# One kernel for a linear-attention layer gated by a quantized FFN: normalized input made during the FFN, and a final stage with fewer operations and ten ring slots

## The diff under test

The 16 chunks of transposed x are normalized at FFN steps 8, 11, ..., 53 instead of the last four steps: through one buffer (`XC_O`), with both parts put into a second one (`XD_O`) and kept in DRAM (`xn_sc`). At the end of the FFN one load of 2 MB for each token block brings them into `RX`, after that block's last `y_mm`. While a chunk is normalized, VectorE also adds twice the chunk to z, so that the last stage's gate is silu(0.5 z): one ScalarE operation, with no statistics, no subtraction on GpSimd and no two operations on VectorE. The ring of that stage has ten slots instead of six. The rows of x for all token blocks have own places and are loaded at the start; the first two dequantizations come ahead of the first block of h, and half of the low parts of h are made by VectorE instead of GpSimd.

```diff
-XC_O = [16384, 17408, 15360]
-NXC = 3
...
-NEX = 6
+XC_O = 6144
+XD_O = 7168
+XR_O = 15360
+XN0 = 8
+XSTEP = 3
+
+NEX = 10
...
+    xn_sc = dram("xn_sc", [NTB, 4, P, 2048], BF16, kind="Internal")
...
         @block.sync
             def load_x_rows(b):
                 for tt in range(4):
-                    if b >= 2:
-                        sync.wait_ge(thd, [8, 24][b - 2])
                     r = 4 * b + tt
-                    sync.dma_start(out=rw(RT_O[b == 1][tt], 1024),
-                                   in_=x_in[r * P:(r + 1) * P, :]
-                                   ).then_inc(xnl[4 * (b == 1) + tt], 16)
+                    sync.dma_start(out=rt(b, tt), in_=x_in[r * P:(r + 1) * P, :]
+                                   ).then_inc(xnl[r], 16)
...
+            def keep_xc(m):
+                tb, q4 = divmod(m, 4)
+                sync.wait_ge(rlo, m + 1)
+                sync.dma_start(out=xn_sc[tb, q4], in_=WB[:, 2 * XD_O:2 * XD_O + 2048]
+                               ).then_inc(xst, 16)
...
             load_x_rows(1)
-            load_dq(2)
-            load_dq(3)
             load_x_rows(2)
             load_x_rows(3)
-            for dc in range(4, 4 * NFB):
+            for dc in range(2, 4 * NFB):
                 load_dq(dc)
+                m, r = divmod(dc - 6 - XN0 + 3, XSTEP)
+                if r == 0 and 0 <= m <= 16:
+                    if m >= 1:
+                        keep_xc(m - 1)
+                    if m < 16:
+                        load_xc(m)
...
+            for tb in range(NTB):
+                sync.wait_ge(ymm, 2 * (LASTN + tb + 1))
+                sync.dma_start(
+                    out=XB[:, 8192 * tb:8192 * tb + 8192].rearrange("r (q w) -> r q w", q=4),
+                    in_=xn_sc[tb].rearrange("q r w -> r q w")).then_inc(xrd[tb], 16)
+                if tb in (1, 2):
+                    load_chunk(tb + 1)
...
         @block.gpsimd
             for dc in range(4, 4 * NFB):
                 dq_lo(dc)
-            for tb in range(NTB):
-                for q4 in range(4):
-                    x_sub(4 * tb + q4)
-                if tb in (1, 2):
-                    split_lo(2 * tb - 2)
-                    split_lo(2 * tb - 1)
+                m, r = divmod(dc - 4 - XN0, XSTEP)
+                if r == 0 and 0 <= m < 16:
+                    x_sub(m)
+            for ci in range(4):
+                split_lo(ci)
...
-            for e in range(4):
-                e_sub(e)
             for e in range(32):
                 e_add(e)
-                if e + 4 < 32:
-                    e_sub(e + 4)
...
         @block.vector
             def x_mul(m):
...
                 vector.tensor_tensor(t, t, a, ALU.mult).then_inc(rmu, 1)
+                vector.drain()
+
+                z = rh(4096 * tb + 1024 * q4, 1024)
+                vector.scalar_tensor_tensor(z, rw(XC_O, 1024), 2.0, z, ALU.mult, ALU.add)
+                vector.drain()
...
-            def e_pre(e):
...
-                vector.tensor_tensor(g, g, rw(MW_O[tb % 2] + 512, 512), ALU.mult
-                                     ).then_inc(emu, 1)
-                vector.drain()
-                vector.scalar_tensor_tensor(g, ex(e, 512), 0.5, g, ALU.mult, ALU.add
-                                            ).then_inc(epr, 1)
-
             def e_mul(e):
                 vector.wait_ge(gsi, e + 1)
                 vector.wait_ge(wod, e + 1)
-                vector.tensor_tensor(ex(e, 512), bank(e % 2), rw(G_O + 512 * (e % 4), 512),
-                                     ALU.mult).then_inc(gmu, 1)
+                vector.tensor_tensor(ex(e, 512), bank(e % 2), ex(e, 512), ALU.mult
+                                     ).then_inc(gmu, 1)
...
                 for j in range(4):
-                    if last:
-                        x_mul(4 * tb + j)
                     if n >= 1:
                         z_add(n - 1, 2 * j)
                         z_add(n - 1, 2 * j + 1)
-                    if last:
-                        x_lo(4 * tb + j)
+                    if xc and j == 1:
+                        x_mul(m)
+                    if xc and j == 3:
+                        x_lo(m)
...
         @block.scalar
             def e_silu(e):
-                scalar.wait_ge(epr, e + 1)
-                g = rw(G_O + 512 * (e % 4), 512)
-                scalar.activation(g, g, AF.Silu).then_inc(gsi, 1)
+
+                scalar.wait_ge(exl[e % NEX], 32 * (e // NEX + 1))
+                scalar.activation(ex(e, 512), ex(e, 512), AF.Silu, scale=0.5).then_inc(gsi, 1)
```

More of the change, by code:

```diff
@@ L51 @@
 DQ_O = [16384, 4096]
-RT_O = [[6144, 7168, 15360, 18432], [8192, 9216, 10240, 11264]]
+RT_O = [6144, 7168, 15360, 18432]
 HT_O = 12288
-XC_O = [16384, 17408, 15360]
-NXC = 3
-MR_O = [18432, 3072]
-MW_O = [16384, 17408]
-G_O = 6144
-NEX = 6
+XC_O = 6144
[4 more added lines that the diff above has]
+NEX = 10
 CHUNKS = [("q", 0, 0), ("k", 0, 0), ("v", 0, 0), ("v", 0, 1)]
@@ L195, in ex, with rt @@
                 return rh(12288 + 1024 * i + o, n)
-            return rw(4096 + 1024 * (i - 4) + o, n)
+            return rw([4096, 5120, 6144, 7168, 0, 2048][i - 4] + o, n)
+        def rt(b, tt):
+            if b == 1:
+                return rw(RT_O[tt], 1024)
+            return rh([0, None, 4096, 8192][b] + 1024 * tt, 1024)
         def st(j):
@@ L204, in build_nc @@
         ldc = sem("ldc")
-        xnl = [sem("xnl%d" % i) for i in range(8)]
+        xnl = [sem("xnl%d" % i) for i in range(16)]
         wsl = [sem("wsl%d" % i) for i in range(2)]
@@ L217, in build_nc @@
         nhi = sem("nhi")
-        nfr = sem("nfr")
-        mrl = [sem("mrl%d" % i) for i in range(2)]
-        xcl = [sem("xcl%d" % i) for i in range(NXC)]
+        nfr = [sem("nfr%d" % i) for i in range(2)]
+        xcl = sem("xcl")
+        xrl = sem("xrl")
         rsb = sem("rsb")
@@ L224, in build_nc @@
         rlo = sem("rlo")
+        xst = sem("xst")
+        xrd = [sem("xrd%d" % i) for i in range(NTB)]
         zsp = [sem("zsp%d" % i) for i in range(NTB)]
@@ L258, in build_nc @@
         zev = sem("zev")
-        mwl = [sem("mwl%d" % i) for i in range(2)]
         exl = [sem("exl%d" % i) for i in range(NEX)]
-        esb = sem("esb")
-        emu = sem("emu")
-        epr = sem("epr")
         gsi = sem("gsi")
@@ L295, in load_dq @@
                                .partition_broadcast(P)).then_inc(dql[s], 16)
[L297 to L302, removed]
             def load_xc(m):
                 tb, q4 = divmod(m, 4)
+                if m == 0:
+                    sync.wait_ge(st2, 32)
+                    sync.wait_ge(thd, 32)
+                else:
+                    sync.wait_ge(rlo, m)
+                if q4 == 0:
+                    for k in range(2):
+                        sync.dma_start(
+                            out=rw([XR_O, 18432][k], 512),
+                            in_=st_sc[k:k + 1, TB * tb:TB * tb + TB].partition_broadcast(P)
+                        ).then_inc(xrl, 16)
                 sync.dma_start(
-                    out=rw(XC_O[m % NXC], 1024).rearrange("r (k t) -> r k t", k=2),
+                    out=rw(XC_O, 1024).rearrange("r (k t) -> r k t", k=2),
                     in_=xt[256 * q4:256 * q4 + 256, TB * tb:TB * tb + TB]
-                    .rearrange("(k r) t -> r k t", r=P)).then_inc(xcl[m % NXC], 16)
+                    .rearrange("(k r) t -> r k t", r=P)).then_inc(xcl, 16)
+            def keep_xc(m):
[3 more added lines that the diff above has]
+                               ).then_inc(xst, 16)
             def load_chunk(ci):
@@ L329, in _ @@
             load_x_rows(1)
-            load_dq(2)
-            load_dq(3)
             load_x_rows(2)
             load_x_rows(3)
-            for dc in range(4, 4 * NFB):
+            for dc in range(2, 4 * NFB):
                 load_dq(dc)
[L337 to L342, removed]
+                m, r = divmod(dc - 6 - XN0 + 3, XSTEP)
[4 more added lines that the diff above has]
+                        load_xc(m)
+            sync.wait_ge(rlo, 16)
             load_chunk(0)
             load_chunk(1)
[L345 to L354, removed]
+            sync.wait_ge(xst, 16 * 16)
+            for tb in range(NTB):
+                sync.wait_ge(ymm, 2 * (LASTN + tb + 1))
+                sync.dma_start(
+                    out=XB[:, 8192 * tb:8192 * tb + 8192].rearrange("r (q w) -> r q w", q=4),
+                    in_=xn_sc[tb].rearrange("q r w -> r q w")).then_inc(xrd[tb], 16)
+                if tb in (1, 2):
+                    load_chunk(tb + 1)
             def load_ex(e):
@@ L374, in _ @@
                     sync.wait_ge(vd, 64)
[L375 to L378, removed]
+                    for e in range(6):
                         load_ex(e)
@@ L394, in _ @@
                     ).then_inc(orl[b], 16)
+            sync.wait_ge(kd, NU)
+            sync.wait_ge(wlo, NCH)
+            for e in range(6, NEX):
+                load_ex(e)
             for e in range(32):
@@ L402, in _ @@
```

(137 more changed lines are left out.)

## The program it belongs to

```python
def reference(x, Wq, Wk, Wv, Wo, gamma, beta, fc1_q, fc1_scales, fc1_bias,
              fc2_q, fc2_scales, fc2_bias):          # x: 8 x 2048 x 1024
    xn = (x - mean(x)) / sqrt(var(x) + 1e-5)
    s = attn(xn)
    g = silu(ffn(xn))
    return x + s * g

def attn(x):                                         # 16 heads of 64
    q, k, v = x @ Wq.T, x @ Wk.T, x @ Wv.T           # by heads
    qf, kf = softplus(q) + 1e-6, softplus(k) + 1e-6
    # for every token t: kv += kf_t v_t^T, z += kf_t
    #                    out_t = (qf_t kv) / (qf_t . z + 1e-6)
    return out @ Wo.T

def ffn(x):
    h = (x - mean(x)) * rsqrt(var(x) + 1e-5) * gamma + beta
    w1 = (fc1_q - 128) * fc1_scales                  # 1024 x 4096, a scale per 128 rows
    w2 = (fc2_q - 128) * fc2_scales                  # 4096 x 1024
    return x + 0.5 * (silu(h @ w1 + fc1_bias) @ w2 + fc2_bias)
```

## The kernel as it stood

| | |
|---|---|
| time, median of 3 runs | 2455.22 us (2453.69 to 2493.32) |
| the profiled execution's own time | 2448.58 us |
| its span, the slowest core | 2447.0 us (cores: 2426.6 to 2447.0) |
| TensorE busy (PE) | 2275.1 us, 93% of the span |
| VectorE (DVE) / ScalarE (ACT) / GpSimd (POOL) busy | 952.9 / 465.3 / 370.3 us |
| mean granted TensorE clock of the cores | 0.973 to 0.981 |
| chain of work that ended last | PE 77%, DMA 9%, POOL 4%, DVE 3% |

### One profiled run, no edit

The page is one execution under the profiler, slowest core; times in us unless marked ns, Lnnn a source line. Parts: engine busy times, 40 slices in busy tenths (PEclk is TensorE's granted clock), DMA queues, the critical chain, the costliest instruction groups (busy, mean ns, idle before and its releaser), DMA issues.

```text
span 2447.0 us, 32002 instructions; the slowest of 8 cores (2426.6 to 2447.0 us)
## 1 busy us (share of the span) xinstructions
PE 2275.1 (93%) x12112; PEld 1189.0 (49%) x12112; DVE 952.9 (39%) x1585; ACT 465.3 (19%) x704; POOL 370.3 (15%) x214
## 2 busy tenths in 40 slices
PE   3869999999999999999999879999999999998666
PEld 2334444444444444444444337667667667653222
DVE  5733333333333333333333762332332332353323
ACT  2321111111111111111111221222222222220000
POOL 3231111111111111110011430000000000222223
PEclk8989999999999999999999989999999999999888
DMA  6232111111111111111112550110110110253443
GB/s 176 70 52 69 52 52 52 52 52 52 52 52 52 48 46 49 49 52 52 52 52 69 132 178 5 31 48 10 39 41 10 47 32 31 71 192 86 99 86 95
DMA packets 58772, 155.40 MB, mean 64 GB/s; under 512 B 6144, under 2 KB 6400, under 8 KB 58624
## 3 DMA queue, kind: packets, MB, share of 16 engines
q1 hardware_dynamic: 54368, 144.95, 21.1%
q10 hardware_dynamic: 4160, 8.39, 1.1%
q0 software_dynamic: 96, 0.02, 0.1%
HBM read 129.20 MB, written 24.13 MB: 63 GB/s over the span
## 4 chain that ended last, share of the span: by engine, by line
PE 77%; DMA 9%; POOL 4%; DVE 3%; issue 3%; SPq 1%; ACT 1%; DVEq 0%; POOLq 0%; ACTq 0%
PE PS L942 23%; PE PS L943 23%; PE PS L944 23%; DMA RH<-z_sc 4%; PE PS L1042 3%; PE PS L1049 2%; DMA RW<-z_sc 2%; PE PS L1006 1%; DMA RW<-s 1%; POOL RW L475 1%; DMA RW<-xt 1%; PE PS L1026 1%; POOL RH L480 1%; PE PS L1014 1%; DMA mask<-maskw 1%
## 5 line engine op out<-in xcount | busy, mean ns | idle before, releaser
L942 PE MATMUL PS<-RX,RW 128*128 128x512 bf16 x1792 | 692.3, 386 | 77.3 <-DVE RH L685 43.6
L943 PE MATMUL PS<-RX,RW 128*128 128x512 bf16 x1792 | 691.9, 386 | 0.0
L944 PE MATMUL PS<-RX,RW 128*128 128x512 bf16 x1792 | 690.8, 385 | 0.0
L942 PE MATMUL PS<-RW 128*128 128x512 bf16 x1024 | 392.5, 383 | 47.5 <-DVE RH L564 25.9
L943 PE MATMUL PS<-RW 128*128 128x512 bf16 x1024 | 392.6, 383 | 0.0
L944 PE MATMUL PS<-RW 128*128 128x512 bf16 x1024 | 392.2, 383 | 0.0
L567 DVE TENSOR_TENSOR RH<-PS,RH 128x512 f32<-128x512 f32 x480 | 319.0, 688 | 140.5 <-PE PS L944 132.8
L555 DVE TENSOR_TENSOR RW<-RW 128x512 bf16<-128x512 f32 x128 | 94.5, 741 | 604.7 <-ACT RW L816 604.7
L942 PEld LDWEIGHTS PS<-RX,RW 128*128 128x128 bf16 x1792 | 177.8, 99 | 294.3 <-issue 107.0
L427 POOL TENSOR_TENSOR RW<-RW 128x1024 bf16<-128x1024 f32 x64 | 136.3, 2130 | 1073.4 <-ACT RW L802 1073.4
L944 PEld LDWEIGHTS PS<-RX,RW 128*128 128x128 bf16 x1792 | 178.0, 99 | 220.0 <-issue 14.8
(11 more groups left out here) (79 smaller groups left out, 1636.4 us busy)
## 6 DMA issues: line engine op xcount, KB each, us to landing
RW<-s SPq DMA_DIRECT2D x64, 512.0 KB, 5.5
RW<-fc1q SPq DMA_DIRECT2D x32, 512.0 KB, 4.3
RW<-fc2q SPq DMA_DIRECT2D x32, 512.0 KB, 4.1
RW<-x_in SPq DMA_DIRECT2D x16, 512.0 KB, 9.7
RW<-xt SPq DMA_DIRECT2D x16, 512.0 KB, 9.4
z_sc<-RH ACTq DMA_DIRECT2D x4, 2048.0 KB, 8.6
o_sc<-RH SPq DMA_DIRECT2D x28, 256.0 KB, 2.1
RX<-o_sc SPq DMA_DIRECT2D x4, 1792.0 KB, 17.0
```

Of the source, the lines that this page charges most:

```text
L942: tensor.matmul(out, lh, rh_, start=start, stop=False)
L943: tensor.matmul(out, lh, rl, start=False, stop=False)
L944: return tensor.matmul(out, ll, rh_, start=False, stop=stop)
```

## A guess before measuring

TensorE was taken to bound the kernel, with time to win only where it waits. Terms of -95 - 25 - 10 + 5 = -125 us gave 2332 us, 8 in 10 between 2308 and 2365.

## Timing with the edit

New time over old: 0.9472, so faster.

The changed kernel takes 2324 us (2323.70 to 2325.31 us in three executions; 2324.12 us in the profiled one), before 2455 us: a ratio of 0.9472, 95% interval 0.9451 to 0.9494. The median of all its executions, 2376.32 us, holds two in which the cores of one die ran at a lower clock than the others, and is not used. The forecast was 2332 us, 2308 to 2365.

A forecast was written before the change was run, and what follows sets the result against it.

The forecast's parts named there:

- the end of the FFN: End of the FFN: with the chunks of x gone from ahead of VectorE's z sums, about 25 us come back.
- the last stage: From its first wait to its last matmul: only TensorE should pace it, 155 us instead of 250.4, 95 us less.
- the start: Start of the kernel: late rows of x no longer hold VectorE, and dequantization comes earlier; 10 us less.
- work added inside the FFN: Inside the FFN: 16 added chunks, most of VectorE's time for them hidden; 5 us more counted.
- a loop through the six ring slots: Last stage: VectorE's product waits for sum, store, load of z and subtraction through six slots; 66 us of TensorE waits.
- the eight tiles of load lead: Last stage: the change asks for loads eight tiles ahead, part of the claimed 95 us less.
- the 144: Last stage: the same bytes in 155 us need 144 GB/s, below the 175 GB/s already reached at the FFN's end.
- its price of 0.216 us a matmul: From the middle of the FFN, 5098 matmuls in 1100 us; applied to the last stage's 720 matmuls, 155 us.
- the forecast's 5 us of VectorE a chunk: Inside the FFN: each of 16 added chunks takes some 5 us of VectorE's time, mostly hidden.
- The danger named in the forecast: Inside the FFN: VectorE waits for chunk subtractions, TensorE stalls 8 us a chunk, 128 us in all, ending about 2458 us.

## Afterwards

### Why the prediction was right

The time fell from 2455 to 2324 us (ratio 0.947) because TensorE, which paces this kernel, stopped waiting in two places: 97 of the 124 us of span came from the last stage and 29 from the end of the FFN. The forecast of 2332 us rested on these two terms (-95 and -25 us) and on two small ones, -10 us for the start and +5 us for work added inside the FFN. Both small ones missed: the start gave 0.6 us, and no cost of the added work can be seen. That the terms add up to -125 us and -124.4 us were measured is in part luck: the start fell 9 us short of its term, and the rest of the FFN came out 9 us better than its two terms.

**The last stage: right, with one part of the reason not needed.** The forecast said that the stage was held by a loop through the six ring slots (sum, store, load and subtraction), not by TensorE, and that 720 matmuls at 0.216 us would leave 155 us. Measured: 155.3 us at a granted clock of 1.00, where it was 250 us at 0.88. What made the loop is the order of GpSimd's work: the subtraction for tile e+4 stood between the sums of tiles e and e+1, and the load it needed was issued only after the sum of tile e. Each tile in the loop so cost two operations of 1.26 us and 4.6 to 10.9 us from the end of the sum to the landing of the load; the 26 subtractions that waited stand 9.1 us apart on average, against 5.2 us of matmuls for a tile. With that subtraction merely moved from four tiles ahead to three in the kernel before, no operation removed, the stage took 168 us and the kernel 2369 us. With the ring of the changed kernel put back from ten slots to six it took 2324 us, the same. So neither the eight tiles of load lead that the forecast counted on nor the smaller amount of work was needed for the bulk of the gain; taking the subtraction out broke the loop. The last 13 us of the stage (168 to 155) came with the subtraction and the two VectorE operations gone, since they stay with six slots. Whether ten slots alone would have broken the loop was not tried. The stage then moved 127 GB/s, under the 144 that the forecast had allowed for. The Trainium skill, "Perfetto Trace Analysis", section "Tensor Engine Instruction (MATMUL, LD_WEIGHTS)", says that ScalarE, VectorE and GpSimd are strict FIFO; the trace agrees for GpSimd, as every subtraction in the loop idles 4.6 us or more with the next sum behind it.

**The clock.** Before, TensorE's waits in the last stage went with granted clocks of 0.88 on average (between its two levels of 2.4 and 1.2 GHz); with the waits gone it was granted 1.00 there. Of the 95 us about 66 were waits by the trace; the matmuls' busy time fell by the other 29 (184.4 to 155.3 us, for 720 and 721 matmuls). The forecast had this in its price of 0.216 us a matmul, taken from the middle of the FFN at a clock of 1.00.

**The end of the FFN: right.** The forecast gave 25 us for the chunks of x gone from the last steps; 29 came. The last four FFN steps had four chunks of x each, with loads of 4.8 to 15.4 us in the chain that ended last, ahead of VectorE's z sums. Without them the stretch takes 149 us instead of 179: TensorE's 21.6 us of waits for z sums are gone, and its matmuls are busy 147.2 us instead of 155.6 at a granted clock of 1.00 instead of 0.94. What is left there is a wait of 1.8 us for ScalarE, as before; the 2 MB loads that bring the parts back (10.4 us each) are never waited for.

**Work added inside the FFN: 5 us forecast, nothing seen.** From 204.5 to 1300 us TensorE is busy all the time at clock 1.00, as before (5098 matmuls from 200 to 1300 us in both kernels), while VectorE's busy time in that stretch rises from 412.8 to 464.5 us. A chunk adds three VectorE operations of 1.2 us each (the forecast's 5 us of VectorE a chunk came from no row) and a wait of 3.2 us for GpSimd's subtraction, but TensorE has no wait for the z sums behind them. The danger named in the forecast, z sums held back by a chunk, is real but not by that road: with a chunk in every step instead of every third, TensorE waited 28 to 42 us for z sums, because the chunk's store and load stood ahead of the next weights in SyncE's queue and VectorE then waited 78 to 95 us for scales. With the two free steps that the change leaves after each chunk neither wait is seen; one free step was not tried.

**The start: the step that failed.** The forecast took 10 us off for early rows of x and an earlier dequantization, and put no price on the low parts of h that the change hands to VectorE; 0.6 came. The rows were early, and VectorE's wait for them was gone, as was TensorE's wait of 9.2 us for GpSimd's dequantization. But with half of the low parts of h to make, VectorE reached the last row statistics at 98.6 us, against 97.3 before. With these parts put back on GpSimd and the early rows kept, it reached them at 92.6 us and the kernel took 2317.5 us, 6.7 less. At the median of the eight cores the start then ended at 193.6 us, against 204.7 before and 202.9 in the changed kernel: the 10 us were there, and the low parts took 9 of them. The larger cost of the start was untouched by the change, as forecast: the load of scales of 36 us. The forecast said only that it follows GpSimd's work; it also stands behind a scatter of 16 KB in elements of 4 bytes. With the scatter moved four dequantizations later the kernel took 2306.7 us, 17.4 less, and TensorE waited for nothing new. The Trainium skill, "DMA: Bandwidth & Descriptors", section "Specifications", gives 512 B as the least transfer for line rate, with a read-modify-write below it, and its section "Issuing engines are not separate DMA queues" says that DMAs of all issuers share the same 16 engines. The trace agrees in kind on the rate and the sharing: during the scatter the engines are busy at mostly under 20 GB/s, and a load from another queue takes 36 us where its median over the kernel is 6.7. No run here shows the read-modify-write, and in what way the scatter slows the load stays open.

### What to carry to other kernels

Where an engine works in order, look at what stands between two of its steps: an operation for a later tile that waits for a load which the step just done has released makes a loop of the whole latency. One tile less of lead on that engine gave 85 of the 97 us of this stage; a deeper ring with that operation in place, which would also release the load earlier, was not tried. Work moved off a critical stage was hidden where the loads it pushes back in a shared queue had two free steps behind it, and not where they had none, so space it by more than one step. Before counting a wait as saved, see what else the change lays on the engine that waited.

### What was not expected of the hardware

A scatter of 16 KB in 4-byte elements made a load of 512 KB on another queue land after 36 us instead of about 6; with the scatter moved, the kernel's time fell by 17 us, more than the 10 us forecast for early rows of x and an earlier dequantization.
